# Skip term written into the convolution's input buffer, halves of the state sum added there by two transfers, and one sine product

### Which function is being tuned?

```python
# Mamba branch: 4096 tokens, 512 inner channels, 16 states per channel
x_conv = silu(causal_conv(x_inner))
def step(h, inp):
    a_t, bx_t, c_t = inp
    h = a_t * h + bx_t
    y_t = jnp.einsum('bdn,bn->bd', h, c_t)      # sum over 16 states
    return (h, y_t)
y = ys.transpose(1, 0, 2) + x_conv * D_param    # the skip term
return y * silu(z) @ out_proj_w.T

# attention branch, per layer: 8 heads of 64
def rotate_half(x):
    x1, x2 = jnp.split(x, 2, axis=-1)
    return jnp.concatenate([-x2, x1], axis=-1)
q = q * cos * scale + rotate_half(q) * sin * scale
k = k * cos / scale + rotate_half(k) * sin / scale
```

### What was edited?

- ScalarE's `skip` writes x_conv times D into `xin` instead of back into `xconv`, after the next chunk's convolution has read `xin`, and directly ahead of the SiLUs that overwrite `xconv`.
- GpSimd's `y(half, 0)` and `y(half, 1)` add the first and second row of `ysum[j]` to `xin`. The skip add to `ysum`, the merge in `ysum` and SyncE's load are gone. The second add waits for the first to land.
- The sine product of `turn` is one instruction over 8 heads x 2 halves x 32 columns, its input read with the halves reversed.
- The stage lists have the new stages; the halo is saved (`tail`) earlier in GpSimd's list.

```diff
-ADDS = STATES // GROUP + 2
+ADDS = STATES // GROUP
...
     def adds_after(g):
         g %= NGROUPS // HALVES
-        return D16 * (g + 2 if g else 1)
+        return D16 * (g + 1)
...
-            def load_y(half):
-                for jj in range(JH):
-                    j = half * JH + jj
-                    sp.wait_ge(*added[j].at(it, D16 * ADDS))
...
-                    sp.wait_ge(*gated.at(it - 1, j + 1))
...
-                    sp.dma_start(xin[:, j, TAPS - 1:], ysum[j, :, 0:T]).then_inc(y_loaded[j].sem, D16)
...
-                lo = tabs[:, 2 * i + 1:2 * i + 2, 0:DH // 2].to_broadcast([P, HEADS, DH // 2])
-                hi = tabs[:, 2 * i + 1:2 * i + 2, DH // 2:DH].to_broadcast([P, HEADS, DH // 2])
-                out = rot[:, i, :].rearrange("p (h d) -> p h d", d=DH)
+                halves = bank(it, (name, a))[:, :].rearrange("p (h b d) -> p h b d", b=2, d=DH // 2)
+                sin = tabs[:, 2 * i + 1, :].rearrange("p (b d) -> p b d", b=2).unsqueeze(1).to_broadcast([P, HEADS, 2, DH // 2])
+                out = rot[:, i, :].rearrange("p (h b d) -> p h b d", b=2, d=DH // 2)
...
-                dve.tensor_tensor(out[:, :, 0:DH // 2], src[:, :, DH // 2:DH], lo, ALU.mult)
-                dve.tensor_tensor(out[:, :, DH // 2:DH], src[:, :, 0:DH // 2], hi, ALU.mult)\
-                   .then_inc(sine_ready.sem, 1)
+                dve.tensor_tensor(out, halves[:, :, ::-1, :], sin, ALU.mult).then_inc(sine_ready.sem, 1)
...
             def gate(half):
                 for jj in range(JH):
                     j = half * JH + jj
-                    dve.wait_ge(*y_loaded[j].at(it, D16))
+                    dve.wait_ge(*y_added[j].at(it, 2 * D16))
...
             def silu(half):
                 for j in range(half * JH, half * JH + JH):
                     act.wait_ge(*filled(it, ("conv", j)))
                     act.wait_ge(*filled(it - 1, ("xdbl",)))
-                    if it:
-                        act.wait_ge(*added[j].at(it - 1, 2 * D16))
+                    act.wait_ge(*u_ready.at(it - 1, j + 1))
+                    act.wait_ge(*skip_ready.at(it - 1, j + 1))
...
             def skip(half):
-                for j in range(half * JH, half * JH + JH):
-                    act.wait_ge(*filled(it, ("xdbl",)))
-                    act.wait_ge(*u_ready.at(it, j + 1))
-                    act.activation(xconv[:, j, :], xconv[:, j, :], ACT.Copy, scale=par[:, C_DP + j:C_DP + j + 1])\
+                later = min(it + 1, CHUNKS - 1)
+                act.wait_ge(*halo_saved.at(later, 1))
+                for j in range(half * JP, half * JP + JP):
+                    act.wait_ge(*filled(later, ("conv", j | 1)))
+                    act.activation(xin[:, j, TAPS - 1:], xconv[:, j, :], ACT.Copy, scale=par[:, C_DP + j:C_DP + j + 1])\
                        .then_inc(skip_ready.sem, 1)
...
-                    pool.dma_start(ysum[j, :, 0:T], xconv[:, j, :], accum_op=ALU.add).then_inc(added[j].sem, D16)
...
-                    pool.dma_start(ysum[j, :, 0:T], ysum[j, :, T:2 * T], accum_op=ALU.add).then_inc(added[j].sem, D16)
+            def add_y(half, n):
+                for j in range(half * JP, half * JP + JP):
+                    if n == 0:
+                        pool.wait_ge(*added[j].at(it, D16 * ADDS))
+                        pool.sem_inc(passed, 1)
+                        pool.wait_ge(*skip_ready.at(it, j + 1))
+                        pool.sem_inc(passed, 1)
+                    else:
+                        pool.wait_ge(*y_added[j].at(it, D16))
+                        pool.sem_inc(passed, 1)
+                    pool.dma_start(xin[:, j, TAPS - 1:], ysum[j, :, n * T:(n + 1) * T], accum_op=ALU.add)\
+                        .then_inc(y_added[j].sem, D16)
```

The stages in the lists of a middle pass, cut to what moves (ScalarE, then GpSimd):

```diff
-... +heads(2) +skip(1) +wo(0) ... +turn(k,4) +hn(1) ++silu(0) ++silu(1) +hT(1) ... +e(6,3) ++skip(0) +pT(6,0) ...
+... +heads(2) +wo(0) ... +turn(k,4) +hn(1) +skip(0) ++silu(0) +skip(1) ++silu(1) +hT(1) ... +e(6,3) +pT(6,0) ...
-... +rot(k,0) merge(1) +turn(k,0) ... +scan +skip(0) +scan ... +skip(1) +turn(k,4) +stats(1) ... +add(21) +scan ++tail ... +scan +merge(0) +add(27) ...
+... +rot(k,0) y(1,0) +turn(k,0) +add(0) +add(1) +scan stats(3) y(1,1) +q(1) ... +turn(k,4) ++tail +stats(1) ... +y(0,0) +add(27) +stats(2) +turn(q,7) +rot(q,7) +rot(k,7) +y(0,1) ...
```

More of the change, by code:

```diff
@@ L43 @@
 JH = NJ // HALVES
+JP = NJ // 2
 NGROUPS = HALVES * STATES // GROUP
@@ L79 @@
[L79 to L87, removed]
+o(7,3) wo(7) sh(3) +v(0) +heads(0) +q(1) +s(0,0) hT(3) +s(0,1) h(3,0) +dt(1) h(3,1) +k(1) h(3,2) h(3,3) h(3,4)
+h(3,5) out(0) w2(3) +pT(0,0) +pT(0,1) +pT(0,2) +pT(0,3) +o(0,0) +rb(0) +o(0,1) out(1) +heads(1) +q(2) +z(0)
@@ new lines @@
++k(2) +z(1) +z(2) +s(1,0) +o(0,2) +s(1,1) +v(1) +o(0,3) +pT(1,0) +pT(1,1) +pT(1,2) +z(3) +pT(1,3) +v(2)
++o(1,0) +o(1,1) +rb(1) +o(1,2) +o(1,3) +wo(0) +heads(2) +q(3) +wo(1) +s(2,0) +s(2,1) +sh(0) +k(3) +pT(2,0)
++pT(2,1) +pT(2,2) +pT(2,3) +v(3) +o(2,0) +o(2,1) +hT(0) +o(2,2) +o(2,3) +h(0,0) +h(0,1) +h(0,2) +h(0,3)
++h(0,4) +h(0,5) +rb(2) ++xnT(0) +heads(3) +w2(0) +s(3,0) +s(3,1) ++xnT(1) +wo(2) +x2T(0) +pT(3,0) ++in(0)
++pT(3,1) +pT(3,2) +o(3,0) +pT(3,3) +q(4) +k(4) +o(3,1) ++in(1) +rb(3) +o(3,2) +o(3,3) ++in(2) +wo(3) ++in(3)
@@ new lines @@
++sh(1) ++conv(0) ++conv(1) +heads(4) +q(5) +hT(1) +k(5) +h(1,0) +h(1,1) +h(1,2) +h(1,3) +h(1,4) +h(1,5) ++xdbl
++v(4) +s(4,0) +s(4,1) +w2(1) +pT(4,0) +pT(4,1) +heads(5) +x2T(1) ++dt(0) +pT(4,2) +pT(4,3) +s(5,0) +q(6)
++o(4,0) +o(4,1) +s(5,1) +k(6) +v(5) +o(4,2) +o(4,3) +rb(4) +pT(5,0) +pT(5,1) +pT(5,2) +pT(5,3) +rb(5) +o(5,0)
++o(5,1) +wo(4) +o(5,2) +o(5,3) +v(6) +wo(5) +sh(2) +heads(6) +q(7) +s(6,0) +k(7) +hT(2) +s(6,1) +h(2,0)
++h(2,1) +h(2,2) +pT(6,0) +h(2,3) +h(2,4) +h(2,5) +pT(6,1) +rb(6) +pT(6,2) +pT(6,3) +o(6,0) +v(7) +w2(2)
@@ L88 @@
++o(6,1) +o(6,2)
 """
@@ L105 @@
 wo(6) +dA wo(7) +turn(q,0) +turn(k,0) +heads(0) hn(3) +v(0) +q(1) hT(3) +e(0,0) +e(0,1) +dA +dA +dA +e(0,2)
[L106 to L119, removed]
@@ L120 @@
-+h(2,1) +h(2,2) +h(2,3) +h(2,4) +h(2,5) +rb(6) +turn(q,7) +turn(k,7) ++dA ++dA +pT(6,1) +pT(6,2) +w2(2)
-+pT(6,3)
++e(0,3) +dA h(3,0) h(3,1) last(3) +dt(2) +dt(3) +k(1) h(3,2) h(3,3) h(3,4) h(3,5) +dA +dA +dA +dA +dA +pT(0,0)
+w2(3) +pT(0,1) +turn(q,1) +turn(k,1) +pT(0,2) +pT(0,3) +dA +rb(0) +dA +dA +start(0) +dA +heads(1) +z(0) +q(2)
++k(2) +z(1) +start(1) +z(2) +dA +dA +e(1,0) +e(1,1) +e(1,2) +e(1,3) +dA +pT(1,0) +pT(1,1) +dA +v(1) +z(3)
++pT(1,2) +pT(1,3) +turn(q,2) +turn(k,2) +rb(1) +v(2) +dA +q(3) +heads(2) +wo(0) +wo(1) +dA +dA +e(2,0) +e(2,1)
@@ new lines @@
++e(2,2) +e(2,3) +k(3) ++xn(0) +pT(2,0) +pT(2,1) +hn(0) +pT(2,2) +pT(2,3) +hT(0) +v(3) +dA +dA +dA +h(0,0)
++h(0,1) +turn(q,3) +h(0,2) +h(0,3) +turn(k,3) +h(0,4) +h(0,5) +dA +rb(2) +dA +heads(3) ++xnT(0) +dA ++xn(1)
++dA +last(0) +w2(0) +dA +dA ++xnT(1) +e(3,0) +e(3,1) +e(3,2) +e(3,3) +pT(3,0) +x2T(0) +dA +wo(2) +pT(3,1)
++pT(3,2) +q(4) +k(4) ++in(0) +pT(3,3) +dA +dA +rb(3) +dA +dA +wo(3) ++in(1) ++in(2) ++in(3) +dA +dA +turn(q,4)
++turn(k,4) +hn(1) +skip(0) ++silu(0) +skip(1) ++silu(1) +hT(1) +q(5) +heads(4) +last(1) +k(5) +dA +dA +dA
@@ new lines @@
++h(1,0) +h(1,1) +h(1,2) +h(1,3) +h(1,4) +h(1,5) +dA +dA ++xdbl +v(4) +turn(q,5) +turn(k,5) +dA +dA +e(4,0)
++e(4,1) +e(4,2) +e(4,3) +w2(1) +dA +pT(4,0) +pT(4,1) +heads(5) +x2T(1) +dA ++dt(0) ++dt(1) +pT(4,2) +q(6)
++pT(4,3) +dA +k(6) +e(5,0) +e(5,1) +e(5,2) +e(5,3) +v(5) +rb(4) +pT(5,0) +pT(5,1) +dA +dA +pT(5,2) +pT(5,3)
++rb(5) +dA +dA +dA +wo(4) +turn(q,6) +turn(k,6) +wo(5) +v(6) +heads(6) +dA +dA +q(7) +hn(2) +k(7) +hT(2)
++e(6,0) +e(6,1) +dA +last(2) +dA +e(6,2) +e(6,3) +pT(6,0) +dA +dA +h(2,0) +h(2,1) +h(2,2) +h(2,3) +h(2,4)
@@ L122 @@
++h(2,5) +rb(6) +turn(q,7) +turn(k,7) ++dA ++dA +pT(6,1) +pT(6,2) +w2(2) +pT(6,3)
 """
 POOL_ORDER = """
-add(30) scan +scan add(31) +rot(q,0) +turn(q,0) +rot(k,0) merge(1) +turn(k,0) +add(0) +add(1) +scan stats(3)
-+q(1) +scan +skip(0) +scan +add(2) +add(3) +scan +rot(q,1) +rot(k,1) +add(4) +q(2) +add(5) +scan +turn(q,1)
+add(30) scan +scan add(31) +rot(q,0) +turn(q,0) +rot(k,0) y(1,0) +turn(k,0) +add(0) +add(1) +scan stats(3)
+y(1,1) +q(1) +scan +scan +add(2) +add(3) +scan +rot(q,1) +rot(k,1) +add(4) +q(2) +add(5) +scan +turn(q,1)
@@ L126 @@
 +turn(k,1) +scan +add(6) +scan +scan +add(7) +add(8) +rot(q,2) +rot(k,2) +scan +add(9) +turn(q,2) +turn(k,2)
[L127 to L130, removed]
@@ L131 @@
-+q(6) +add(23) +add(24) +rot(q,6) +rot(k,6) +scan +q(7) +add(25) +turn(q,6) +turn(k,6) +scan +add(26) +scan
-+merge(0) +add(27) +stats(2) +turn(q,7) +rot(q,7) +rot(k,7) +scan ++q(0) +add(28) +add(29) +turn(k,7) +scan
-+carry2 +scan
++q(3) +scan +scan +turn(q,3) +add(10) ++norm(0) +rot(q,3) +stats(0) +add(11) +rot(k,3) +carry ++norm(1) +scan
++scan +turn(k,3) +add(12) +add(13) +scan +q(4) +add(14) +add(15) +scan +scan +scan ++halo +add(16) +add(17)
++rot(q,4) +rot(k,4) +turn(q,4) +scan +turn(k,4) ++tail +stats(1) +scan +add(18) +add(19) +q(5) +rot(q,5) +scan
@@ L134 @@
```

(76 more changed lines are left out.)

159 lines of the change are left out of this document (61 added, 98 removed).

### Where does the old version spend its time?

One profiled execution on the slowest core, in us unless ns is written; L12 is line 12 of the kernel. 1 busy time (PEld: TensorE's weight loads), 2 busy tenths in 40 slices (PEclk: granted clock), 3 DMA queues, 4 the chain that ended last, 5 costly groups with the idle time before them and its releaser, 6 DMA issues. The chain is left out here.

```text
span 2088.5 us, 44037 instructions
## 1 busy us (share of the span) xinstructions
PE 1899.0 (91%) x14080; PEld 1330.6 (64%) x14080; DVE 1850.7 (89%) x2502; ACT 1675.5 (80%) x4124; POOL 1165.1 (56%) x1214
## 2 busy tenths in 40 slices
...
GB/s 156 175 215 207 182 241 229 182 202 232 199 258 162 190 269 182 228 204 214 227 215 194 205 234 220 236 171 207 226 207 254 166 190 265 171 210 228 209 141 48
DMA packets 131860, 425.52 MB, mean 204 GB/s; under 512 B 13584, under 2 KB 34832, under 8 KB 113072
## 3 DMA queue, kind: packets, MB, share of 16 engines
...
## 5 line engine op out<-in xcount | busy, mean ns | idle before, releaser
L761 DVE TENSOR_TENSOR_SCAN hb<-dA,state,hb 128x512 f32<-128x512 f32 x512 | 639.7, 1290 | 3.7 <-ACT dA L937 3.7
L937 ACT ACTIVATE dA<-dt_sb,par 128x512 f32<-128x512 f32 x512 | 350.9, 729 | 57.7 <-DMA ysum<-dA 56.4
L1157 POOL COPY state<-hb 128x2 f32<-128x2 f32 x256 | 241.1, 942 | 276.1 <-DVE hb L761 275.9
L1173 POOL DMA_DIRECT2D ysum<-dA x256 | 223.1, 892 | 298.9 <-DVE dA L768 173.8
L754 DVE TENSOR_TENSOR hb<-u_sb,bc 128x1024 f32<-128x1024 f32 x256 | 316.3, 1235 | 5.3 <-POOL state L1157 4.1
L768 DVE TENSOR_TENSOR dA<-hb,bc 128x1024 f32<-128x1024 f32 x256 | 318.7, 1245 | 0.0
L1499 PE MATMUL ring<-hT,w 128*128 128x256 f32 x1280 | 293.4, 386 | 8.8 <-ACT hT L1085 4.3
L1039 ACT ACTIVATE rot<-rot,rnorm 128x64 f32<-128x64 f32 x1024 | 255.5, 338 | 57.0 <-POOL rnorm L1242 49.9
L1499 PEld LDWEIGHTS ring<-hT,w 128*128 128x128 f32 x1280 | 242.0, 192 | 56.8 <-ACT hT L1085 14.8
L1242 POOL TENSOR_TENSOR rnorm<-rnorm,powers 128x8 f32<-128x8 f32 x128 | 262.3, 2049 | 23.5 <-POOL rnorm L1239 22.0
L1064 ACT ACTIVATE probs<-ring,nmax 128x256 f32<-128x256 f32 x512 | 235.0, 483 | 26.1 <-DVE nmax L843 25.0
(11 more groups left out here) (122 smaller groups left out, 3533.3 us busy)
## 6 DMA issues: line engine op xcount, KB each, us to landing
bc<-bc_rows SPq DMA_DIRECT2D x128, 1024.0 KB, 6.1
ysum<-dA POOLq DMA_DIRECT2D x256, 512.0 KB, 8.2
rot<-sq POOLq DMA_DIRECT2D x128, 256.0 KB, 6.8
...
```

The costliest lines, as they stand in the source:

```text
L761: dve.tensor_tensor_scan(hb[:, k % H_RING, :], dA[:, k % DA_RING, :], hb[:, k % H_RING, :], state[:, k:k + 1], ALU.mult, ALU.add).then_inc ...
L937: act.activation(dA[:, k % DA_RING, :], dt_sb[:, j, :], ACT.Exp, scale=par[:, C_ALOG + n:C_ALOG + n + 1]).then_inc(dA_ready.sem, 1)
L1157: pool.tensor_copy(state[:, 2 * m:2 * m + 2], hb[:, slot:slot + 2, T - 1]).then_inc(state_saved.sem, 1)
```

### How long did it take before?

| | before |
|---|---|
| median of 3 runs | 2089.02 us (2087.57 to 2095.54) |
| the profiled execution | 2090.28 us, span 2088.5 us |
| TensorE matmuls, busy | 1899.0 us, 91% |
| VectorE, busy | 1850.7 us, 89% |
| ScalarE, busy | 1675.5 us, 80% |
| GpSimd, busy | 1165.1 us, 56% |
| granted TensorE clock, mean | 0.984 of full |
| transfers | 425.52 MB, 204 GB/s |

### What happened to the run time?

The edit cost 0.67% of the run time.

The kernel after takes 2105.24 us (median of 5 runs, 2101.89 to 2107.03) where the kernel before takes 2088.59 us beside it: ratio 1.0067, interval 1.0048 to 1.0085. That is 0.67% slower, some 14 us by the ratio. The profiled execution took 2107.03 us, its span 2105.2 us.

What follows compares the result with a forecast made beforehand. VectorE and TensorE together were taken to bound the middle of the kernel. About 10.5 us from the sine product and 1.5 us for the transfers gave 2089.0 - 12 = 2077 us, range 2060 to 2091.

Steps and rivals of the forecast that it cites:

- some 2.4 us later for a chain with slack: ScalarE's four skip copies per chunk stay, but stand before the next chunk's SiLUs, delaying a chain assumed to have slack.
- 148 ns per turn: VectorE's sine product: one 680 ns instruction for two of 414 ns, 128 times, 18.9 us in all.
- 55% of its 18.9 us: Share of VectorE's sine saving taken to reach the end, 10.5 us, as TensorE's work is unchanged and its stretch nearly full.
- its way to the slower side: GpSimd's in-order waits between y adds, two per chunk, 1.75 us each beyond slack: 28 us lost, 2105 us; slower: 0.11.
- the 7.7 us of the forecast: Median time to landing of transfers on ysum, used for GpSimd's wait between the first and second y add.
- The transfers saved: Around y, two transfers per tile instead of three, 32 fewer; shorter ScalarE and GpSimd waits for adds, counted 1 to 2 us.

### Why was the prediction wrong?

**The measured outcome and its main cause.** The kernel became 0.67% slower (2105.24 against 2088.59 us, ratio 1.0067), where 0.6% faster was forecast. The main cause is the place of ScalarE's four skip copies per chunk, which multiply x_conv by D. As they now write into the convolution's input buffer and read what the SiLUs overwrite, they stand between the two, and ahead of the squares of the next queries and keys. With the copies left out of the kernel after, it ran at 0.9976 of the kernel before, 19.0 us less; with them left out of the kernel before, that ran at 0.9976 too, only 5.0 us less. So the copies cost 14.0 us more in the new kernel than in the old (uncertain by some 6 us), and without them the two kernels are equal. In the trace ScalarE's square comes 7.40 us after the last normalization in each middle pass, instead of 4.95 to 5.11, and VectorE stands 14.9 us ahead of it at the seven places, instead of 1.6; without the copies both are back.

**The step that failed: "some 2.4 us later for a chain with slack".** The size was right, 4 x 0.7 us less a little, and the slack was assumed. For the chain that starts at the SiLUs, up to VectorE's wait for the exponentials ahead of its scans, it was there in the middle passes: that wait is 2.0 us before and 1.7 after. The copies also delay whatever follows them in ScalarE's list, and there the squares follow, which VectorE takes with its own list in order. The profile of before had a warning: VectorE's largest idle time of all was its wait for ScalarE's squares, 57.4 us, though 29.1 of them lie in the first 300 us. After, it was 80.1 us; between 290 and 1781 us, 38.1 instead of 21.6, and 30.4 and 32.3 in two other kernels that are the same up to there. The busy time of ScalarE as a whole did not change (1675.5 and 1675.2 us); the place of the copies did.

VectorE's wait for the squares is one of at least two ways by which the delay can reach the time. ScalarE's copy of the feed-forward's input (`hT`) follows the SiLUs as well, and TensorE's wait for it rose from 4.3 to 11.6 us, and fell to 4.2 without the copies. No run delays one of the two alone.

**The sine product: right way, size off by more than two.** 148 ns per turn were counted, from durations of 2 x 414 and 680 ns. VectorE's instructions overlap at their ends. From the start of the first sine instruction to the start of the cosine product it is 662 ns with two and 598 ns with one, in the mean of 128 turns; so a turn gives 64 ns and all of them 8.2 us, not 18.9. Reading the halves in reverse costs nothing: the instruction takes the same 680 ns as the cosine product. Start to start, 256 columns more cost 598 - 331 = 267 ns, which leaves 64 ns that an instruction costs whatever its size, an estimate on a straight line through the two sizes. The Trainium skill, Advanced Engine Details and Errata, section The Read-Write Bubble, says that on ScalarE and VectorE the memory latency shows between instructions and not within one; a fixed part of 64 ns fits that, and no run here shows that it is memory latency.

**Whether that gain reaches the end.** The prediction let 55% of its 18.9 us reach the end. The sine product alone made the kernel before 3.8 us faster (ratio 0.9982, 0.9966 to 0.9998). In its trace the six middle passes took 1481.0 us instead of 1489.6, 8.6 us less, and 96 turns of 64 ns make 6.1, so the whole gain arrived there; the last pass began 10.8 us early and the span ended only 3.2 us early. With the new y path and the moved copies the six middle passes took 1495.0 us with two products and 1494.4 with one (1493.5 and 1493.7 in the two kernels that are the same up to there), and the ratio moved from 1.0074 to 1.0067, less than the intervals. So there the gain is all but gone, and what sets the pace of a pass in its place is not shown. It also means that the parts do not add up: the new y path with the moved copies costs 5.4 us in these six passes beside two products and 13.4 us beside one.

**GpSimd's wait for the first of two transfers.** The prediction had this as its way to the slower side and put 2105 us on it, by 1.75 us in each of 16 waits. The number fits by chance. In the middle passes the second transfer is listed 11 to 14 us behind the first, whose landing takes 5.8 us in the median of all (11.3 at most; the 7.7 us of the forecast were over all transfers on the sum, most of them of 512 KB), and no wait is left. The first pass has 1.10 and 1.58 us. In the last pass the lists have them closer at two places, and GpSimd stood 6.67, 2.92 and 3.77 us. With those waits taken away, and the second row of the sum left out there, the kernel took 8.2 us less by the ratio (1.0028), with the transfers only moved later 6.1 us less (1.0038). So this is a second cause, each size uncertain by some 5 us. It is the smaller one: taking away the copies gained more than taking away the waits, clear of the intervals (0.9976, at most 0.9996, against 1.0028, at least 1.0013). In the one trace of the kernel after, most of the 16.7 us lie in the last pass all the same, 12.7 against 4.8 in the six middle passes: in the middle passes the sine product's gain hides most of what the copies cost, as without the copies they take 1477.3 us instead of 1494.4.

The costs do not add up either: 14.0 and 6 to 8 less 3.8 is more than the 14.0 measured, though within the uncertainties. Leaving out the copies also shortened the last pass in the trace, from 321.6 to 315.4 us, so the two causes may overlap there.

**The transfers saved.** In the trace of the kernel after, the waits on the sum are shorter: GpSimd's 55.7 us instead of 85.5 and ScalarE's 45.5 instead of 56.4. That the transfers saved did this, as forecast, is not shown. The kernel with the same transfers and two sine products has 83.9 and 58.5 us, and the kernel with the old transfers and one sine product 64.8 and 47.1. The 1 to 2 us put on this cannot be seen in the time.

**What stays open.** Why the last pass takes back what the middle passes gain from the sine product was not isolated. In that trace the in-order waits of the last pass are about as long as before (GpSimd's for adds 21.4 us and before 19.4, ScalarE's for TensorE ahead of its feed-forward 19.4 and before 17.9), which fits a pass that VectorE does not bind, and no run separates the reasons.
